# Raw tensor with the two column parities side by side, and a last stage that reads 16 KB pieces into three buffers and writes whole units from two

### What is the reference?

```python
B, CIN, COUT, H, W, K, KS = (8, 32, 32, 512, 512, 4, 3)
pooled = x.mean(axis=(2, 3))
att = softmax(pooled @ w_att.T + b_att, axis=1)
k_comb = einsum('bk,koiuv->boiuv', att, kernels)      # one kernel per sample
out = vmap(conv_one)(x, k_comb)                       # 3x3, stride 1, SAME, float32
mean = out.mean(axis=(0, 2, 3)); var = out.var(axis=(0, 2, 3))
scale = (gamma * rsqrt(var + EPS))[None, :, None, None]
return maximum((out - mean[None, :, None, None]) * scale + beta[None, :, None, None], 0)
```

### What was edited?

The raw tensor has one row for each channel and row parity, and the two column parities of a tile stand beside each other in it, so a unit is read in 16 KB pieces (still four DMAs of 1 MB). The first two units are read into `ahead`; all later ones go round three buffers (`head`, `rest` and the first half of `ahead`). The output is made in two buffers of a whole unit: `arena` and the second half of `ahead`. ScalarE normalises a whole unit with two instructions and writes it with one DMA of 32 KB pieces; the last unit goes in two halves. The first two units both go through `arena`, as the second half of `ahead` still holds the second unit's input. Register loops become unrolled code.

```diff
@@ -56,9 +56,11 @@
     BANK = 512
     CHUNKS = TILES * 4
     RING_OUT = 2
-    RING_IN = 4
+    RING_IN = 3
+    EARLY = 2
     QUAD = 4
     UNITS = CO // QUAD
+    ALL_UNITS = B * UNITS
     STRETCH = WIN * X
     UNIT = QUAD * FLAT
     HALVES = 2
@@ -75,15 +77,13 @@
-        PITCH = TILES * WIN * X + 1024
-        raws = [nc.dram_tensor(f"raw_conv{i}", [B // 2, P, PITCH], F32, kind="Internal").ap() for i in range(2)]
+        PITCH = 2 * TILES * STRETCH + 1024
+        raws = [nc.dram_tensor(f"raw_conv{i}", [B // 2, 2 * CO, PITCH], F32, kind="Internal").ap() for i in range(2)]
         arena = sb("arena", [P, 4, FLAT])
         raw_tile = arena[:, 0:2, :].rearrange("p s (w c) -> p s w c", w=WIN)
-        norm_tile = arena[:, :, :].rearrange("p (s k) (w r c f) -> p s f r (k w) c", s=RING_OUT, r=2, f=2, c=X)
-        flat_tile = arena[:, :, :].rearrange("p (s k) x -> p s (k x)", s=RING_OUT)
         x_tile = sb("x_tile", [P, 2, LOADED, W])
         ahead = sb("ahead", [P, 2, UNIT])
@@ -101,7 +101,9 @@
             flat = tensor[:, :, :, :].rearrange("p s w c -> p (s w c)").bitcast(F32)
             return flat[:, 0:UNIT]
-        read_tile = [ahead[:, i, :] for i in range(2)] + [as_unit(head), as_unit(rest)]
+        early_tile = [ahead[:, i, :] for i in range(2)]
+        read_tile = [as_unit(head), as_unit(rest), ahead[:, 0, :]]
+        out_tile = [ahead[:, 1, :], arena[:, :, :].rearrange("p s x -> p (s x)")]
         k_raw = ahead[:, 0, 0:CI * KS * KS].rearrange("p (i u v) -> p i u v", i=CI, u=KS)
         k_rows = ahead[:, 0, FLAT:FLAT + 2 * KS * P].rearrange("p (r v g i) -> p r v g i", r=2, v=KS, g=G)
@@ -140,6 +142,7 @@
         x_loaded = [sem(f"x_loaded{i}") for i in range(2)]
         pool_loaded = [sem(f"pool_loaded{i}") for i in range(2)]
         raw_written = [sem(f"raw_written{i}") for i in range(2)]
+        early_loaded = [sem(f"early_loaded{i}") for i in range(EARLY)]
         read_loaded = [sem(f"read_loaded{i}") for i in range(RING_IN)]
         out_written = [sem(f"out_written{i}") for i in range(RING_OUT)]
         pool_summed = sem("pool_summed")
@@ -215,6 +218,18 @@
                 return []
             return [(t + 2, slot)]
+        def unit_steps(n):
+
+            return 2 * n
+
+        def out_slot(n):
+
+            return 1 if n == 0 else n % 2
+
+        def out_count(slot, n):
+
+            return 16 * sum(2 if m == ALL_UNITS - 1 else 1 for m in range(n) if out_slot(m) == slot)
+
         block = ctx.enter_context(nc.Block())
         @block.sync
@@ -291,43 +306,29 @@
             all_samples(sp, sample)
-            def read(b, u, slot, i):
-                src = raws[i][bass.ds(b - i * B // 2, 1), bass.ds(QUAD * G * u, QUAD * G), 0:TILES * STRETCH]
-                src = src.rearrange("b (c q) (t x) -> (b c) t q x", c=QUAD, x=STRETCH)
+            def read(n, to, signal):
+                b, u = n // UNITS, n % UNITS
+                i = b // (B // 2)
+                src = raws[i][b - i * B // 2, 2 * QUAD * u:2 * QUAD * (u + 1), 0:2 * TILES * STRETCH]
+                src = src.rearrange("(c r) (t x) -> c t r x", c=QUAD, t=TILES)
                 for c in range(QUAD):
-                    dst = read_tile[slot][c:P:QUAD, :].rearrange("p (q x) -> p q x", q=G)
-                    sp.dma_start(dst, src[c, :, :, :]).then_inc(read_loaded[slot], 16)
+                    sp.dma_start(to[c:P:QUAD, :].rearrange("p (r x) -> p r x", r=2), src[c, :, :, :]).then_inc(signal, 16)
             for s in range(2):
                 sp.wait_ge(raw_written[s], 16 * TILES // 2)
-            for s in range(RING_IN):
-                if s == 1:
-                    sp.wait_ge(w_sum_chain, W_SUM_STEPS * B)
-                if s == 2:
-                    sp.wait_ge(pair_done, PAIRS * B * TILES)
-                read(0, s, s, 0)
-            for s in range(2):
-                sp.wait_ge(raw_written[s], 16 * B * TILES // 2)
-
-            def ring(b, v, next_b, next_v, i):
-
-
-                for s in range(RING_IN):
-                    u = UNITS * b + RING_IN * v + s
-
-                    sp.wait_ge(normalised, 2 * HALVES * u + 2 * HALVES)
-                    read(next_b, RING_IN * next_v + s, s, i)
-
-            for i in range(2):
-                with sp.Fori(i * B // 2, (i + 1) * B // 2 - 1) as b:
-                    ring(b, 0, b, 1, i)
-                    ring(b, 1, b + 1, 0, i)
-                b = (i + 1) * B // 2 - 1
-                ring(b, 0, b, 1, i)
-                if i == 0:
-                    ring(b, 1, b + 1, 0, 1)
+            read(0, early_tile[0], early_loaded[0])
+            sp.wait_ge(w_sum_chain, W_SUM_STEPS * B)
+            read(1, early_tile[1], early_loaded[1])
+            sp.wait_ge(pair_done, PAIRS * B * TILES)
+            for n in range(EARLY, ALL_UNITS):
+                slot = (n - EARLY) % RING_IN
+                if n == EARLY + 2:
+                    sp.wait_ge(normalised, unit_steps(1))
+                if n >= EARLY + RING_IN:
+                    sp.wait_ge(normalised, unit_steps(n - RING_IN + 1))
+                read(n, read_tile[slot], read_loaded[slot])
             for s in range(RING_OUT):
-                sp.wait_ge(out_written[s], 16 * QUAD * B * UNITS)
+                sp.wait_ge(out_written[s], out_count(s, ALL_UNITS))
         @block.gpsimd
         def _(pool):
@@ -417,8 +418,8 @@
             def write_raw(b, t, slot, i):
                 act.wait_ge(raw_copied, PAIRS * (TILES * b + t) + PAIRS)
-                dst = raws[i][bass.ds(b - i * B // 2, 1), :, bass.ds(WIN * X * t, WIN * X)]
-                dst = dst.rearrange("b p x -> (b p) x")
+                dst = raws[i][bass.ds(b - i * B // 2, 1), :, bass.ds(2 * STRETCH * t, 2 * STRETCH)]
+                dst = dst.rearrange("b p (f x) -> (b p) f x", f=2)
                 act.dma_start(dst, raw_tile[:, slot, :, :].rearrange("p w x -> p (w x)")).then_inc(raw_written[slot], 16)
@@ -475,36 +476,39 @@
             nc.scalar.activation(by_channel[:, 2, :], by_channel[:, 1, :], ACT.Sqrt).then_inc(sqrt_ready, 1)
             act.wait_ge(scale_ready, 2)
-            def write(b, u, half):
-                act.wait_ge(normalised, 2 * HALVES * (UNITS * b + u) + 2 * half + 2)
-                dst = out[bass.ds(b, 1), bass.ds(QUAD * u, QUAD), :, :]
-                dst = dst.rearrange("b c (t h r) x -> h (b c) t (r x)", t=TILES, h=HALVES)
-                for c in range(QUAD):
-                    act.dma_start(dst[half, c, :, :], flat_tile[c:P:QUAD, half, :]).then_inc(out_written[half], 16)
-
-            def normalise(b, v, first=False):
-                for s in range(RING_IN):
-
-                    act.wait_ge(read_loaded[s], 16 * QUAD * (UNITS // RING_IN * b + v) + 16 * QUAD)
-                    c = bass.ds(RING_IN * v + s, 1)
-                    source = read_tile[s].rearrange("p (r f h w x) -> p h f r w x", r=2, f=2, h=HALVES, x=X)
-                    for half in range(HALVES):
-                        if not first or s > 0:
-
-                            act.wait_ge(out_written[half], 16 * QUAD * (UNITS * b + RING_IN * v + s))
-                        elif half == 0:
-                            for i in range(2):
-                                act.wait_ge(raw_written[i], 16 * B * TILES // 2)
-                        for f in range(2):
-                            nc.scalar.activation(norm_tile[:, half, f, :, :, :], source[:, half, f, :, :, :], ACT.Relu,
-                                                 bias=unit_shift[:, c], scale=unit_scale[:, c]).then_inc(normalised, 1)
-                        write(b, RING_IN * v + s, half)
-
-            normalise(0, 0, first=True)
-            normalise(0, 1)
-            with act.Fori(1, B) as b:
-                normalise(b, 0)
-                normalise(b, 1)
+            def natural(tensor):
+                return tensor.rearrange("p (w r c f) -> p f r w c", r=2, f=2, c=X)
+
+            def planes(tensor):
+                return tensor.rearrange("p (r f w x) -> p f r w x", r=2, f=2, x=X)
+
+            for n in range(ALL_UNITS):
+                b, u = n // UNITS, n % UNITS
+                if n < EARLY:
+                    act.wait_ge(early_loaded[n], 16 * QUAD)
+                    source = planes(early_tile[n])
+                else:
+                    slot = (n - EARLY) % RING_IN
+                    act.wait_ge(read_loaded[slot], 16 * QUAD * ((n - EARLY) // RING_IN + 1))
+                    source = planes(read_tile[slot])
+                to = out_slot(n)
+                if n == 0:
+                    for i in range(2):
+                        act.wait_ge(raw_written[i], 16 * B * TILES // 2)
+                elif out_count(to, n):
+                    act.wait_ge(out_written[to], out_count(to, n))
+                if n == 2:
+                    act.wait_ge(normalised, unit_steps(2))
+                parts = 2 if n == ALL_UNITS - 1 else 1
```

(9 more changed lines are left out.)

### What does the profiler show before the change?

The page is one execution under the profiler, slowest core; times in us unless marked ns, Lnnn a source line. Parts: engine busy times, 40 slices in busy tenths (PEclk is TensorE's granted clock), DMA queues, the critical chain, the costliest instruction groups (busy, mean ns, idle before and its releaser), DMA issues.

```text
span 4228.9 us, 46249 instructions
## 1 busy us (share of the span) xinstructions
PE 2874.5 (68%) x12320; PEld 2316.0 (55%) x12320; DVE 2386.3 (56%) x2232; ACT 2719.1 (64%) x1826; POOL 4.5 (0%) x14
## 2 busy tenths in 40 slices
PE   0999999999999999999999999999100000000000
PEld 0888888888888888888888888888000000000000
DVE  1787878888887888888788888878100000000000
ACT  8777777777777777777777776555444444444444
POOL 0000000000000000000000000000000000000000
PEclk9999999999999999999999999999555555555555
DMA  9988888898898888889888887666999999999998
GB/s 373 298 290 296 290 294 293 276 309 290 280 305 294 293 290 296 290 280 306 295 293 291 294 291 237 200 201 236 405 428 429 428 428 428 427 428 429 428 429 355
DMA packets 324470, 1376.61 MB, mean 326 GB/s; under 512 B 62032, under 2 KB 62288, under 8 KB 209744
## 3 DMA queue, kind: packets, MB, share of 16 engines
q1 hardware_dynamic: 262992, 839.31, 57.6%
q10 hardware_dynamic: 61440, 536.92, 31.7%
HBM read 838.06 MB, written 536.87 MB: 325 GB/s over the span
## 4 chain that ended last, share of the span: by engine, by line
PE 68%; DMA 14%; ACT 4%; issue 4%; ACTq 3%; another core or an unknown queue 3%; SPq 2%; DVE 0%; DVEq 0%
PE ps L751 68%; DMA out_dram<-arena 6%; DMA rest<-raw_conv 5%; ACT arena L499 4%; ACTq L483 3%; SPq L299 2%; DMA ahead<-raw_conv 2%; DMA arena<-in_x_dram 2%; DVE sample_mv L622 0%; DVE rest L589 0%; DVE w_sum L573 0%; ACT arena L371 0%; SPq L226 0%; PE ps L721 0%
## 5 line engine op out<-in xcount | busy, mean ns | idle before, releaser
L751 PE MATMUL ps<-head,w_head 128*128 128x512 f32 x4096 | 1121.4, 395 | 10.4 <-DVE head L596 10.1
L751 PE MATMUL ps<-rest,w_head 128*128 128x512 f32 x4096 | 1120.6, 395 | 0.0
L751 PE MATMUL ps<-head,w_rest 128*128 128x512 f32 x4096 | 1120.5, 395 | 0.0
L589 DVE TENSOR_TENSOR rest<-x_tile,head 128x2560 fp32r<-128x2560 f32 x256 | 723.5, 2826 | 459.0 <-ACT head L388 457.8
L413 ACT ACTIVATE arena<-ps 128x1024 f32<-128x1024 f32 x512 | 520.2, 1016 | 571.3 <-PE ps L751 571.3
L751 PEld LDWEIGHTS ps<-head,w_head 128*128 128x128 f32 x4096 | 770.2, 188 | 196.0 <-issue 13.2
L751 PEld LDWEIGHTS ps<-head,w_rest 128*128 128x128 f32 x4096 | 770.6, 188 | 184.3 <-DVE w_rest L582 0.2
L751 PEld LDWEIGHTS ps<-rest,w_head 128*128 128x128 f32 x4096 | 769.0, 188 | 187.0 <-DVE rest L603 4.2
L388 ACT ACTIVATE head<-x_tile 128x2560 fp32r<-128x2560 f32 x256 | 644.3, 2517 | 177.8 <-ACT arena L413 173.5
L608 DVE BATCH_NORM_STATS2 stats<-arena 128x512 f32 (+1 forms) x1024 | 633.0, 681 | 14.4 <-ACT arena L413 6.6
L407 ACT ACTIVATE head<-head 64x2072 fp32r<-64x2072 f32 x256 | 496.6, 1940 | 8.1
(11 more groups left out here) (66 smaller groups left out, 116.9 us busy)
## 6 DMA issues: line engine op xcount, KB each, us to landing
arena<-in_x_dram SPq DMA_DIRECT2D x256, 1024.0 KB, 7.6
raw_conv<-arena ACTq DMA_DIRECT2D x256, 1024.0 KB, 5.9
out_dram<-arena ACTq DMA_DIRECT2D x512, 512.0 KB, 9.0
x_tile<-in_x_dram SPq DMA_DIRECT2D x2040, 128.0 KB, 2.6
ahead<-raw_conv SPq DMA_DIRECT2D x128, 1024.0 KB, 43.2
head<-raw_conv SPq DMA_DIRECT2D x64, 1024.0 KB, 43.9
rest<-raw_conv SPq DMA_DIRECT2D x64, 1024.0 KB, 44.1
x_tile<-in_x_dram SPq DMA_DIRECT2D x512, 64.0 KB, 2.7
```

What stands on the lines that cost most here:

```text
L589: nc.vector.tensor_tensor(split_view(rest, slot), x_view(slot), split_view(head, slot).bitcast(F32), ALU.subtract).then_inc(rest_ready, 1)
L751: last = nc.tensor.matmul(ps[:, 4 * slot + bank, :], w[:, s, :], part[:, slot, 2 * bank:2 * bank + 2, at:at + X], start=(i == 0 and s == 0 ...
```

### What were the times without the change?

| | us |
|---|---|
| time before, median of 3 runs | 4229.63 (4229.62 to 4230.47) |
| the profiled execution's own time | 4230.76 |
| span of the profile | 4228.9 |
| TensorE busy | 2874.5 (68%) |
| ScalarE busy | 2719.1 (64%) |
| VectorE busy | 2386.3 (56%) |

### What was expected?

TensorE was taken to bound the kernel up to 2900 us, full DMA engines the last stage. 4229.6 - 26 (packets) + 13 (start) - 3 (end) gave about 4214 us, range 4180 to 4240.

### Did it help?

Run time stayed within half a per cent, up by 0.48%.

The changed kernel took 4249.23 us (median of 5 runs, 4245.54 to 4258.44) against 4229.63 us before (5 runs, 4228.71 to 4233.29). The ratio is 1.0048, with a 95% interval from 1.0038 to 1.0059: slower by 0.5%, about 20 us. The execution that was profiled is the longest of the five, 4258.44 us with a span of 4256.6 us, so its differences are some 9 us larger than those of the median.

The account below looks back on a forecast made before the run.

Parts of the forecast that it names:

- The step that failed: Last stage, DMA engines full: bytes stay the same, so only packet cost beyond bytes and idle queue time can change.
- The gain of the packets: Last stage: 16384 read, 8192 write and 7168 small packets fewer save 26 us, at an assumed 20 ns per small one.
- The start: Start of last stage: first write waits 8.6 us instead of 4.3, second unit waits for it; 13 us of idle DMA.
- The end: End of last stage, queues already half idle (0.53): fewer and larger writes may give back 3 us.
- The way to the other side: Last stage: packets cost nothing beyond bytes, coarse output buffers leave a queue empty at times; about 4245 us, slower 0.20.
- 12 in the ring: Last stage after the start: two coarse output buffers leave a queue empty now and then, 12 us more.

### Why was the prediction wrong?

It was forecast that the change makes the kernel faster, 4214 us by a sum of -26 us for cheaper packets, +13 us for the start and -3 us for the end, in a range of 4180 to 4240 us. Measured were 4249.2 us against 4229.6, about 20 us slower.

**The main cause.** The 32 KB pieces of the output write (a piece is one stretch of bytes of a DMA, and the profile shows each as a packet). With them, packets of the read queue and of the write queue are delayed now and then, mostly up to twice their usual time, and while this lasts the 16 DMA engines appear busy and move less: 418 GB/s instead of 428 in a steady stretch of 950 us. In the last stage such delays come to 33.4 us over the 16 engines, against 2.0 before. With the write alone put back to 16 KB pieces, issued at the same moment from the same buffers, the delays fall to 6.0 us and the kernel takes 4224.8 us. The four combinations of piece sizes in the changed kernel's ring, that is with its input and output buffers and their order (median time; slow is the sum of these delays over 16 engines in the profiled execution, which need not be the median one):

```
                      writes 32 KB            writes 16 KB
reads 16 KB       4249.2 us, slow 33.4    4224.8 us, slow 6.0
reads  8 KB       4259.0 us, slow 35.7    4228.4 us, slow 7.7
```

Halving the write pieces is worth 24 and 31 us. What halving the read pieces costs, 4 and 10 us here, is not clear of noise: the intervals overlap, and with 8 KB reads and 32 KB writes the six executions fall into two groups, 4243 to 4249 and 4269 to 4274 us. The lower row also settles a rival cause, that the write queue runs empty and starts again: its pauses of over 1.5 us, from 100 us into the stage to 80 us before its end, sum to 365 us with 32 KB writes and 258 us with 16 KB writes (in the upper row to 276 and 39 us), and yet the delays go.

**The step that failed.** "The bytes stay the same, so only the cost of a packet beyond its bytes, and idle time of the queues, can change": the prediction took the time of a byte as given, by two rows in which packets of 8 and 16 KB cost nearly the same for each byte, and carried it on to 32 KB. Nothing in the profile before had a 32 KB packet. Its usual time does follow the line (1213 ns), but its mean was 1245 ns, and the 16 KB reads beside it took 628 ns on average against a usual 611. The term that the prediction had at nothing, packets longer than their usual time, came to 33.4 us, 31.4 more than before.

**The gain of the packets.** The mechanism was right and the term too large, 26 us forecast and 15.8 measured. The equation (fixed cost of a large packet is 6 ns plus a quarter of a small one's) was good, but 20 ns for a small packet was a guess. The packet records show 9 ns for a small one and 7 to 9 ns beyond the bytes for a large one (twice 309 is 618, against 611; twice 611 is 1222, against 1213): 16384 x 7, 8192 x 9 and 7168 x 9 ns, over 16 engines, give 15.8 us.

**The start.** 13 us were forecast. In the first 100 us of the stage the engines got through packets worth 93.8 us at their usual times, where they had done 101.1: 7 us lost, of which 5 are idle time and 2 slow packets. The mechanism was as described (the second unit waited 17.7 us for the first one's write, and the engines' share fell to 0.62 in the 10 us in which it was normalised), only smaller.

**The end.** 3 us back were forecast. In the last 80 us the engines are idle for some 7 us instead of some 17, so 9 us come back. The idle time of start and end together is thus 4 us in the change's favour, where 10 us of loss were forecast. It is not certain in each execution: a kernel with the same reads and the same 32 KB pieces, written to a scratch tensor, was idle for some 14 us there.

**The way to the other side.** The prediction gave 4245 us for it, close to the measured time, but for another reason: it saw a queue empty now and then in the ring. Nor do its terms add up to that: with no gain, 13 us at the start and 12 in the ring 4229.6 becomes 4254.6; 4245 comes out only if the 9 us that it worked out for small packets of 0 ns are still taken off. From 100 us into the stage to 80 us before its end, idle time less the overlap of the queues went from about -11 us to -1, so some 10 us may be that; with the write in 16 KB pieces, which removes the loss, it is -7.8. But three further profiles of kernels with 16 KB reads and 32 KB writes show -5 to -6, and a fourth 0, so part of it is scatter between executions. The slow packets of the same stretch add 29.1 us, where before they added 1.6. A time that fits does not make the story right.

**What stays open.** What in the chip delays packets when 32 KB pieces are written. It is not four channels taken in turn or one DMA of 4 MB (writing by channel, in four DMAs, took 4247.2 us), not the distance of the raw rows (rows 4 KB longer took 4249.5 us), not that the written pieces are 32 KB apart (at 36 KB apart, into a scratch tensor, 4247.1 us, and 4252.2 us at 32 KB apart into the same kind of tensor). The slow writes gather in the last quarter of a unit's write, which is not explained. Nor is a 32 KB piece the only thing that brings it: the kernel before with the 16 KB reads alone took 4263.9 us, with 34.8 us of delays, mostly in the reads at the beginning of a unit: their queue had run empty, and half of the delays fell in the 4 us after it started again. So 32 KB writes are shown as the cause in this kernel, not as a rule for all.

### What carries over to other kernels?

In a stage like this one, with the DMA engines full, merging pieces beyond 16 KB has little to win (here 9 ns for each packet saved) and can lose more: change the size of reads and of writes one at a time, in the ring that will use them. Read GB/s beside the busy share, since engines that are "full" at 1.00 may still move 2.3% less, and look at the mean and the median of a packet's duration, which part when packets are delayed. Putting the writes back to 16 KB pieces and keeping the rest of this change gives 4224.8 us, 0.13% faster than before (interval 0.03% to 0.23%).

### What did the hardware show that was not expected?

The usual packet times are sharp: 309, 611 and 1213 ns for 8, 16 and 32 KB, which over 16 engines is 424, 429 and 432 GB/s. The Trainium skill, "DMA: Bandwidth & Descriptors", section "Where 436 GB/s comes from", puts the ceiling of the paths into SBUF at 435 GB/s. The usual packets of this case come within 1 to 3% of that, which would leave larger pieces little room.

Where both queues have work they share the engines by packets, not by bytes. In the 4 us from 3564 us of the kernel before, with 16 KB writes (q10) and 8 KB reads (q1), each queue got 96 packets through, the small ones included:

```profile
q10 hardware_dynamic: 96, 1.05, 61.6%
q1 hardware_dynamic: 96, 0.66, 38.9%
```

The write queue, with the longer pieces, had the larger share. With equal pieces the reads of the kernel before landed after 14 us instead of 44, and ScalarE came to wait for the writes. The size of a piece thus also sets which queue runs dry.

The 16 KB reads alone made the old ring 32 us slower (4263.9 us against 4231.4 beside it). In the new ring, with 16 KB writes, the kernel takes 4224.8 us with them and 4228.4 us with 8 KB reads, a difference that is not clear of noise.
